# Graph attention in two layers on one core: the first layer's sum of all projected rows by 16 additions on GpSimd and two products with ones, in place of 32 f32 products on TensorE

## The chip, the cores and the metric

One core of one Trainium2 chip runs the kernel. The metric is the time of one execution in microseconds (us) of device time, the median of several runs. Engines are named as the profile names them: PE is TensorE's matmul side and PEld its weight loads, DVE is VectorE, ACT is ScalarE, POOL is GpSimd, SP is SyncE.

## The reference

4096 rows x of 128 f32 values and a sparse 0/1 matrix `adj` of 4096 x 4096 (int32) go through two graph attention layers, each ahead of its addition to x normalised and cut at zero:

```python
# layer 0
H = relu(layernorm(x)) @ W_fc + b_fc
scores = (H @ w_att[:d])[:, None] + (H @ w_att[d:])[None, :] + b_att
alpha = softmax(where(adj > 0, scores, -1e9), axis=1)
x = x + alpha @ H
# layer 1: 4 heads of 32 columns
h = relu(layernorm(x)) @ W
e = leaky_relu(si[:, :, None] + sj.T[None, :, :])
attn = softmax(where(adj > 0, e, -9e15), axis=-1)
x = x + (gamma * layernorm(attn @ h) + beta)
```

A row of `adj` without any one in it gets the same weight for every column, so its output is the mean of all 4096 rows of H. That is what the sum of all projected rows is for: `alpha @ H` of such a row is that sum divided by 4096. The second layer needs the sum of its own h for the same reason.

## The kernel before, in words

The 4096 rows lie as 32 blocks of 128 rows on the partitions, two blocks to a tile `t` (16 tiles). `hx` (128 x 32 x 136, f32) holds the projected rows, columns 0 to 127 the row itself, the columns behind it the two attention terms.

**Projection of layer 0, tile by tile.** PE turns the normalised rows (`flip`, L1388), ACT copies the turned tile out of PSUM (L615), PE projects it (`project`, L1394), and DVE scales two blocks and adds the bias into `hx` (`scaled`, L849; its first operand is in PSUM, the bias row `bias0` and the scale `rstd` in SBUF); the second instruction of a tile raises `h0_made`. After tiles 3, 7 and 11 DVE also compares a quarter of the first adjacency rows (`compare`, L844, 128 x 2048 int32 in SBUF).

**The maximum of the attention terms.** DVE reduces one column of `hx` (L863), PE turns the result into one row (L1427), DVE reduces that (L866, raises `max_one`), PE spreads the value with a product with ones (L1436), DVE takes it (L868), ACT makes the weights `wj` with Exp (L632).

**The sum of the projected rows.** `add_columns(c)` (L1431) multiplies a matrix of ones with the four blocks of chunk `c` (8 chunks), all 32 products accumulating in one PSUM region `ps_colsum`; each f32 product of 128 x 128 stands as two matmuls in the trace. PE's order is: the row of L1427, chunk 0 of the sum, the product of L1436, then chunks 1 to 7. `colsum_read` counts the chunks.

**The operand of the aggregation.** For each chunk DVE multiplies the rows with `wj` in place (`scale_rows`, L885, after `colsum_read` of that chunk, since it overwrites what PE sums), ACT casts to bf16 (L638), DVE subtracts (L892), ACT casts the rest (L643), DVE makes the lowest part (L898, raises `v0_made`). Three comparisons of L844 stand between the chunks. In step 8 DVE copies the sum from PSUM to `hsum0` (L912).

**The aggregation.** PE turns masks (`turn`, L1410) and multiplies adjacency blocks with `v0` (`aggregate`, L1452, 32 matmuls of 388 columns a block). The first four blocks go chunk by chunk as `v0_made` comes; after that PE runs through the other 28, with the second layer's projection between them. POOL's queue in this stage runs `keep_rows` (L521, L524, L527) and sums the second layer's rows into `colsum` (L536), after a wait for `cent_made`, at 77.6 us.

**Memory.** `colsum` is the first 128 columns of the array `bd` (128 x 256 f32), which is not otherwise used until the second layer's exponentials. Layer 1, after 271 us, is a stream of matmuls (L1530) with comparisons on ACT and DVE.

POOL's order before: constants, the clearing of `colsum` at 1.8 us, the wait for `beta`, two loads of `xb` (L531, at 13.8 us), then `keep_rows`.

Of the kernel before, what the change touches and what calls it, by code (L numbers as in the profile page):

```python
# [22 lines left out]
def gnn_two_layers(nc, x, adj, w_fc, b_fc, w_att, b_att, w1, a1, gamma, beta, out):  # L23
# [9 lines left out]
    ALU = mybir.AluOpType  # L33
# [3 lines left out]
    N, D = x.shape  # L37
    P = 128
    NB = N // P
    NT = NB // 2  # L40
# [23 lines left out]
    with ctx:  # L64
# [3 lines left out]
        def sem(name):  # L68
            return ctx.enter_context(nc.semaphore(name))
# [22 lines left out]
        hx = sb("hx", [P, NB, E1], f32)  # L92
# [19 lines left out]
        CH = 4  # L112
        NCH = NB // CH
# [23 lines left out]
        ident, ones = spare[:, 0:P], spare[:, P:2 * P]  # L137
# [15 lines left out]
        bd = sb("bd", [P, HEADS, NB, 2], f32)  # L153
# [7 lines left out]
        max4 = sb("max4", [P, HEADS], f32)  # L161
        diag4 = sb("diag4", [HEADS, HEADS], f32)

        colsum = bd[:, :, :, :].rearrange("p h j k -> p (h j k)")[:, 0:D]

        t_a = cent[:, 0, :].rearrange("p (h b) -> p h b", b=NB)
# [22 lines left out]
        ps_colsum = ps[:, 6 * BANK + P:6 * BANK + P + D]  # L189
# [21 lines left out]
        h0_made = sem("h0_made")  # L211
# [70 lines left out]
        o_bias_made = sem("o_bias_made")  # L282
        o_x1 = [sem(f"o_x1_{k}") for k in range(2)]
        beta_in = sem("beta_in")
        x1_beta = sem("x1_beta")
        o_norm = sem("o_norm")
        o_gam = sem("o_gam")
# [26 lines left out]
        def flat(ap):  # L314
            return ap.rearrange("p a c -> p (a c)")
# [187 lines left out]
        def _(pool):  # L503
# [7 lines left out]
                nc.gpsimd.affine_select(out=m[:, :], in_=m[:, :], compare_op=ALU.not_equal, fill=1.0,  # L511
                                        base=0, pattern=[[-1, P]], channel_multiplier=1).then_inc(consts, 1)

            nc.gpsimd.memset(colsum[:, :], 0.0).then_inc(colsum_steps, 1)
            pool.wait_ge(colsum_steps, 1)

            def keep_rows(s):

# [10 lines left out]
            pool.wait_ge(beta_in, 16)  # L529
            for s in range(2):  # L530
                pool.dma_start(flat(xb[:, s]), x_v[:, s]).then_inc(xb_in[s], 16)  # L531
            for s in range(NT):
                keep_rows(s)
                pool.wait_ge(h1_made, 2 * s + 2)
                for B in (2 * s, 2 * s + 1):
                    nc.gpsimd.tensor_tensor(colsum[:, :], colsum[:, :], row(hx, B, slice(0, D)), ALU.add)\  # L536
                        .then_inc(colsum_steps, 1)
                    pool.wait_ge(colsum_steps, B + 2)
# [264 lines left out]
        def _(dve):  # L803
# [77 lines left out]
            nc.vector.memset(v0[:, :, W0 - 1:W0], 1.0).then_inc(one_made, 1)  # L881
            def scale_rows(c):
                js = slice(c * CH, (c + 1) * CH)
                dve.wait_ge(colsum_read, c + 1)
                nc.vector.tensor_tensor(hx[:, js, 0:C0], hx[:, js, 0:C0],  # L885
                                        wj[:, js].unsqueeze(2).to_broadcast([P, CH, C0]), ALU.mult)\
                    .then_inc(v0_scaled, 1)
# [15 lines left out]
            for k in range(NCH + 2):  # L903
                if k < NCH:
                    scale_rows(k)
                if 1 <= k < NCH + 1:
                    take_high(k - 1)
                if k >= 2:
                    make_low(k - 2)
                if k == NCH:  # L910
                    dve.wait_ge(colsum_read, NCH)
                    nc.vector.tensor_copy(hsum0[:, :], ps_colsum).then_inc(hsum_read, 1)  # L912
                if 1 <= k < 4:
                    compare(1, k)
# [459 lines left out]
        def _(pe):  # L1374
# [23 lines left out]
            def turn(B, halves=(0, 1)):  # L1398

                for hf in halves:  # L1400
                    n = 2 * B + hf
                    t, q = B // 2, 2 * (B % 2) + hf
                    if q == 0:
                        pe.wait_ge(masked_act, t + 1)
                    else:
                        pe.wait_ge(masked, t * len(DVE_Q) + DVE_Q.index(q) + 1)
                    if n >= 2:
                        pe.wait_ge(adj_kept, n - 1)
                    for a in range(NT // 2):
                        last = nc.tensor.transpose(ps_words[hf][:, a * P:(a + 1) * P],  # L1410
                                                   mask_words[q][:, a * P:(a + 1) * P], ident_h[:, :])
                    last.then_inc(transposed, 1)
# [3 lines left out]
            for t in range(NT + 1):  # L1416
# [6 lines left out]
                if t == 10:  # L1423
# [2 lines left out]
            pe.wait_ge(max_part, 1)  # L1426
            nc.tensor.matmul(ps[0:1, 5 * BANK:5 * BANK + P], small[:, 0:1], ident[:, :],  # L1427
                             start=True, stop=True).then_inc(max_row, 1)
            def add_columns(c):
                for B in range(c * CH, (c + 1) * CH):  # L1430
                    last = nc.tensor.matmul(ps_colsum, ones[:, :], hx[:, B, 0:D], start=(B == 0), stop=(B == NB - 1))  # L1431
                last.then_inc(colsum_read, 1)

            add_columns(0)
            pe.wait_ge(max_one, 1)
            nc.tensor.matmul(ps[:, 7 * BANK:7 * BANK + 1], ones[0:1, :], small[0:1, 2:3],  # L1436
                             start=True, stop=True).then_inc(max_all, 1)

            for c in range(1, NCH):
                add_columns(c)  # L1440

            def aggregate(B, chunks=range(NCH)):

# [28 lines left out]
            for c in range(NCH):  # L1472
                if c == 4:
                    aggregate(2, range(4))
                if c == 5:
                    aggregate(3, range(5))
                for B in range(2 if c < 4 else 3 if c < 5 else 4):
                    aggregate(B, [c])
                if c == 0:
                    turn(2, [1])  # L1480
                if c == 1:
                    turn(3, [0])
                if c == 2:
                    turn(3, [1])
            pe.wait_ge(hsum_read, 1)
            for t in range(2, NT + 3):
                s = t - 3
# [142 lines left out]
```

## Time and profile before

| | |
|---|---|
| median of 3 runs | 674.35 us (672.95 to 675.8) |
| profiled execution, its own time | 674.07 us |
| its span, first to last instruction | 672.3 us |
| mean granted TensorE clock | 0.979 |
| PE busy in the span | 611.2 us (91%) |
| DVE busy | 552.7 us (82%) |
| ACT busy | 503.4 us (75%) |
| POOL busy | 169.1 us (25%) |

The span is cut into stages by what PE does: projection to 38 us, the hand-over with the sum of rows to 54 us, the aggregation to 256 us, a second hand-over to 271 us, layer 1 to the end. Busy shares are averages over these stages; a stage's bound is read from the chain of waits and from the timelines of that stage. Times in the timelines are us from the start of the span; a row that merges several instructions has their number behind an x, and the time in square brackets is how long the engine was idle before, with what ended it.

### The profile page before, as it was taken

The numbers are of one execution on the slowest core, as the hardware profiler recorded it, in microseconds if no ns is written. First come the engines' busy times: TensorE is split into PE (matmuls) and PEld (weight loads), VectorE is DVE, ScalarE is ACT, GpSimd is POOL, SyncE is SP. The second block draws the span as 40 slices with busy tenths as digits, with TensorE's granted clock in tenths as the row PEclk, the third lists the DMA queues.
The fourth block names the chain that finished last, engine by engine and source line by source line (L and its number), as shares of the span: only waits on it lengthen the run. The fifth ranks groups of instructions, "written<-read, shape, count | busy, mean of one in ns | idle before, by whom it ended". The sixth has DMA issues, their size and how long they took to land.

```text
span 672.3 us, 22434 instructions
## 1 busy us (share of the span) xinstructions
PE 611.2 (91%) x9998; PEld 531.5 (79%) x9998; DVE 552.7 (82%) x950; ACT 503.4 (75%) x446; POOL 169.1 (25%) x216
## 2 busy tenths in 40 slices
PE   0799999999999995799999999999999999999980
PEld 0775666666666663799999999999999999999970
DVE  4886765654665567998999999999999999999987
ACT  0785554555464558699899999799998899997942
POOL 1000022211322223221432333332324223412220
PEclk9999999999999997899999999999999999999995
DMA  6875699899899710686786884895895877868863
GB/s 220 338 277 208 230 421 385 317 350 365 318 336 344 278 64 24 155 162 132 179 169 157 157 166 122 159 191 127 168 180 129 166 151 170 167 140 175 169 156 105
DMA packets 31711, 138.31 MB, mean 206 GB/s; under 512 B 3840, under 2 KB 8832, under 8 KB 22144
## 3 DMA queue, kind: packets, MB, share of 16 engines
q0 software_dynamic: 15360, 54.53, 41.3%
q1 hardware_dynamic: 15248, 81.93, 32.2%
q8 instruction: 79, 1.29, 0.8%
q10 hardware_dynamic: 1008, 0.43, 0.3%
q14 instruction: 16, 0.13, 0.0%
HBM read 82.28 MB, written 4.26 MB: 129 GB/s over the span
## 4 chain that ended last, share of the span: by engine, by line
PE 59%; DVE 23%; ACT 8%; DMA 4%; issue 4%; SPq 0%; DVEq 0%; ACTq 0%
PE ps L1530 29%; PE ps L1452 23%; DVE arena_a L935 5%; ACT arena_a L698 4%; PE ps L1410 4%; DMA arena_a<-adjT 3%; DVE arena_a L925 2%; DVE arena_b L1132 2%; PE ps L1394 2%; ACT arena_b L698 2%; DMA arena_b<-in_x_dram 2%; DVE arena_b L935 1%; DVE arena_b L1120 1%; DVE cent_hT L1198 1%; DVE arena_a L1120 1%
## 5 line engine op out<-in xcount | busy, mean ns | idle before, releaser
L1530 PE MATMUL ps<-arena_b,arena_a 128*128 128x99 bf16 x6144 | 290.1, 208 | 9.6 <-DVE arena_a L935 4.4
L1530 PEld LDWEIGHTS ps<-arena_b,arena_a 128*128 128x128 fp8e4 x6144 | 279.9, 98 | 13.8 <-issue 5.5
L698 ACT ACTIVATE arena_a<-arena_a,nsj 128x2048 int8<-128x2048 f32 x130 | 249.7, 1992 | 15.2 <-PE ps L1530 15.1
L1452 PE MATMUL ps<-arena_b,adjT 128*128 128x388 bf16 x1024 | 174.4, 327 | 1.5 <-DVE arena_b L898 1.5
L1452 PEld LDWEIGHTS ps<-arena_b,adjT 128*128 128x128 fp8e4 x1024 | 99.0, 97 | 67.8 <-issue 1.8
L596 ACT ACTIVATE adjT<-ps 128x1024 uint16<-128x1024 uint16 x64 | 62.4, 1020 | 92.8 <-PE ps L1410 92.7
L935 DVE TENSOR_TENSOR arena_a<-arena_a,adjT 128x1024 uint32<-128x1024 uint32 x96 | 116.9, 1228 | 12.2 <-ACT arena_a L698 7.3
L543 POOL DMA_DIRECT2D arena_a<-adjT x80 | 78.2, 978 | 136.4 <-PE ps L1530 136.4
L1530 PE MATMUL ps<-arena_b 128*128 128x99 bf16 x2048 | 101.0, 207 | 1.6 <-issue 1.2
L1530 PEld LDWEIGHTS ps<-arena_b 128*128 128x128 fp8e4 x2048 | 94.3, 97 | 2.3 <-issue 1.7
L698 ACT ACTIVATE arena_b<-arena_a,nsj 128x2048 int8<-128x2048 f32 x48 | 92.4, 1991 | 0.0
L925 DVE TENSOR_SCALAR arena_a<-arena_a,nsj 128x2048 int8<-128x2048 f32 x62 | 79.7, 1285 | 3.1 <-PE ps L1530 3.1
L844 DVE TENSOR_SCALAR arena_a<-arena_a 128x2048 fp8e4<-128x2048 int32 x48 | 58.1, 1213 | 3.5 <-DMA arena_a<-in_adj_dram 3.5
L1011 DVE RECIPROCAL rstd<-std 128x2 f32<-128x2 f32 x16 | 2.7, 166 | 61.7 <-ACT std L668 55.3
L935 DVE TENSOR_TENSOR arena_b<-arena_b,adjT 128x1024 uint32<-128x1024 uint32 x32 | 39.1, 1221 | 2.0 <-DVE arena_b L925 0.5
L536 POOL TENSOR_TENSOR bd<-bd,hx 128x128 f32<-128x128 f32 x32 | 14.7, 459 | 91.4 <-ACT hx L687 83.7
L1410 PEld LDWEIGHTS ps<-ident_h,arena_a 128*128 128x128 f16 x512 | 31.4, 98 | 5.5 <-DVE arena_a L844 1.4
L1410 PE MATMUL ps<-ident_h,arena_a 128*128 128x128 f16 x512 | 34.3, 219 | 1.1 <-ACT adjT L596 1.1
L604 ACT ACTIVATE arena_a<-arena_a,columns 128x2048 fp8e4<-128x2048 int32 x16 | 32.1, 2006 | 1.3 <-DMA arena_a<-in_adj_dram 1.3
L543 POOL DMA_DIRECT2D arena_b<-adjT x16 | 18.1, 1130 | 59.6 <-PE ps L1530 59.6
L1132 DVE TENSOR_REDUCE arena_b<-ps 128x132 f32<-128x396 f32 x64 | 31.2, 559 | 0.0
L521 POOL TENSOR_TENSOR arena_b<-arena_b,late 128x256 f32<-128x256 f32 x16 | 11.6, 727 | 63.8 <-DVE cent_hT L1018 62.6
(161 smaller groups left out, 477.6 us busy)
## 6 DMA issues: line engine op xcount, KB each, us to landing
arena_a<-in_adj_dram SPq DMA_DIRECT2D x64, 1024.0 KB, 7.3
arena_a<-adjT POOLq DMA_DIRECT2D x80, 512.0 KB, 6.2
arena_a<-si_rows SPq DMA_DIRECT2D x8, 1024.0 KB, 4.5
arena_b<-adjT POOLq DMA_DIRECT2D x16, 512.0 KB, 5.5
arena_b<-in_x_dram SPq DMA_DIRECT2D x4, 512.0 KB, 7.6
arena_b<-in_x_dram POOLq DMA_DIRECT2D x16, 128.0 KB, 6.2
x_rows<-arena_b POOLq DMA_DIRECT2D x16, 128.0 KB, 2.8
arena_a<-x_rows SPq DMA_DIRECT2D x2, 1024.0 KB, 5.8
```

The source lines that it names most:

```text
L536: nc.gpsimd.tensor_tensor(colsum[:, :], colsum[:, :], row(hx, B, slice(0, D)), ALU.add)\
L543: pool.dma_start(unit_u16[slot(u)], adj_word[:, n, g * HALF:(g + 1) * HALF], accum_op=ALU.add).then_inc(rest_in[slot(u)], 16)
L596: nc.scalar.activation(to, of, ACT.Copy, scale=KEEP, bias=KEEP_HALVES if q else KEEP_SIGNS).then_inc(adj_kept, 1)
L604: nc.scalar.activation(mask[0], stage[0], ACT.Sign, bias=neg_half[:, :], saturate=False).then_inc(masked_act, 1)
L698: return nc.scalar.activation(unit_i8[slot(u)][:, :, p], srow[g], ACT.Sign, scale=-1.0, bias=nsj[:, h, 2 * n + p:2 * n + p + 1])
L844: nc.vector.tensor_scalar(mask[q], stage[q], 0.0, -0.5, ALU.is_gt, ALU.add, saturate=False).then_inc(masked, 1)
L925: nc.vector.tensor_scalar(unit_i8[slot(u)][:, :, 1], srow[g], nsj[:, h, j:j + 1], float(ONE), ALU.is_gt, ALU.mult).then_inc(cmp_dve, 1)
L935: nc.vector.tensor_tensor(unit_u32[slot(u)], unit_u32[slot(u)], adjacency(g, jj, k), ALU.bitwise_and).then_inc(q_made, 1)
L1132: nc.vector.tensor_reduce(res[:, 2 * n:2 * n + 2].rearrange("p a b c -> p (a b) c"), ps_acc[:, n, 0:4 * W1].rearrange("p (a s c) -> p a c ...
L1410: last = nc.tensor.transpose(ps_words[hf][:, a * P:(a + 1) * P], mask_words[q][:, a * P:(a + 1) * P], ident_h[:, :])
L1452: last = nc.tensor.matmul(ps_l0[s % 2][B % 2], adj_f8[:, J // 2, B * P:(B + 1) * P, J % 2], v0[:, J, :], start=(J == 0), stop=(J == NB - 1))
L1530: return nc.tensor.matmul(ps_acc[:, n // 2, at:at + W1], unit_f8[slot(u)][:, n * P:(n + 1) * P, p], v1[:, group].rearrange("q s c -> q (s ...
```

## The change

GpSimd adds each tile of `hx` (128 x 2 x 128 f32) to `pair_sum`, which is the whole of `bd`, as soon as DVE has made that tile: 16 additions, each waiting for `h0_made` and for the addition before it. The 32 products of `add_columns` leave PE's queue; in their place two products of ones with the two halves of `pair_sum` stand behind chunk 3 of the first aggregated blocks. DVE's `scale_rows(c)` waits for the addition of that chunk's second tile instead of for the products. `colsum` is cleared by GpSimd after those two products have read `pair_sum`, in place of at the start.

```diff
--- before.py
+++ after.py
@@ -161,6 +161,7 @@
         max4 = sb("max4", [P, HEADS], f32)
         diag4 = sb("diag4", [HEADS, HEADS], f32)
 
+        pair_sum = bd[:, :, :, :].rearrange("p h j k -> p (h j k)").rearrange("p (k d) -> p k d", d=D)
         colsum = bd[:, :, :, :].rearrange("p h j k -> p (h j k)")[:, 0:D]
 
         t_a = cent[:, 0, :].rearrange("p (h b) -> p h b", b=NB)
@@ -282,6 +283,7 @@
         o_bias_made = sem("o_bias_made")
         o_x1 = [sem(f"o_x1_{k}") for k in range(2)]
         beta_in = sem("beta_in")
+        pair_steps = sem("pair_steps")
         x1_beta = sem("x1_beta")
         o_norm = sem("o_norm")
         o_gam = sem("o_gam")
@@ -511,8 +513,7 @@
                 nc.gpsimd.affine_select(out=m[:, :], in_=m[:, :], compare_op=ALU.not_equal, fill=1.0,
                                         base=0, pattern=[[-1, P]], channel_multiplier=1).then_inc(consts, 1)
 
-            nc.gpsimd.memset(colsum[:, :], 0.0).then_inc(colsum_steps, 1)
-            pool.wait_ge(colsum_steps, 1)
+            nc.gpsimd.memset(pair_sum[:, :, :], 0.0).then_inc(pair_steps, 1)
 
             def keep_rows(s):
 
@@ -529,6 +530,14 @@
             pool.wait_ge(beta_in, 16)
             for s in range(2):
                 pool.dma_start(flat(xb[:, s]), x_v[:, s]).then_inc(xb_in[s], 16)
+            for t in range(NT):
+                pool.wait_ge(h0_made, t + 1)
+                pool.wait_ge(pair_steps, t + 1)
+                nc.gpsimd.tensor_tensor(pair_sum[:, :, :], pair_sum[:, :, :], hx[:, 2 * t:2 * t + 2, 0:D], ALU.add)\
+                    .then_inc(pair_steps, 1)
+            pool.wait_ge(colsum_read, 1)
+            nc.gpsimd.memset(colsum[:, :], 0.0).then_inc(colsum_steps, 1)
+            pool.wait_ge(colsum_steps, 1)
             for s in range(NT):
                 keep_rows(s)
                 pool.wait_ge(h1_made, 2 * s + 2)
@@ -881,7 +890,7 @@
             nc.vector.memset(v0[:, :, W0 - 1:W0], 1.0).then_inc(one_made, 1)
             def scale_rows(c):
                 js = slice(c * CH, (c + 1) * CH)
-                dve.wait_ge(colsum_read, c + 1)
+                dve.wait_ge(pair_steps, 1 + (c + 1) * (CH // 2))
                 nc.vector.tensor_tensor(hx[:, js, 0:C0], hx[:, js, 0:C0],
                                         wj[:, js].unsqueeze(2).to_broadcast([P, CH, C0]), ALU.mult)\
                     .then_inc(v0_scaled, 1)
@@ -908,7 +917,7 @@
                 if k >= 2:
                     make_low(k - 2)
                 if k == NCH:
-                    dve.wait_ge(colsum_read, NCH)
+                    dve.wait_ge(colsum_read, 1)
                     nc.vector.tensor_copy(hsum0[:, :], ps_colsum).then_inc(hsum_read, 1)
                 if 1 <= k < 4:
                     compare(1, k)
@@ -1426,18 +1435,9 @@
             pe.wait_ge(max_part, 1)
             nc.tensor.matmul(ps[0:1, 5 * BANK:5 * BANK + P], small[:, 0:1], ident[:, :],
                              start=True, stop=True).then_inc(max_row, 1)
-            def add_columns(c):
-                for B in range(c * CH, (c + 1) * CH):
-                    last = nc.tensor.matmul(ps_colsum, ones[:, :], hx[:, B, 0:D], start=(B == 0), stop=(B == NB - 1))
-                last.then_inc(colsum_read, 1)
-
-            add_columns(0)
             pe.wait_ge(max_one, 1)
             nc.tensor.matmul(ps[:, 7 * BANK:7 * BANK + 1], ones[0:1, :], small[0:1, 2:3],
                              start=True, stop=True).then_inc(max_all, 1)
-
-            for c in range(1, NCH):
-                add_columns(c)
 
             def aggregate(B, chunks=range(NCH)):
 
@@ -1482,6 +1482,11 @@
                     turn(3, [0])
                 if c == 2:
                     turn(3, [1])
+                if c == 3:
+                    pe.wait_ge(pair_steps, NT + 1)
+                    for k in range(2):
+                        last = nc.tensor.matmul(ps_colsum, ones[:, :], pair_sum[:, k, :], start=(k == 0), stop=(k == 1))
+                    last.then_inc(colsum_read, 1)
             pe.wait_ge(hsum_read, 1)
             for t in range(2, NT + 3):
                 s = t - 3
```

## Rows read from the trace of the kernel before

**Rows 1.** Busy time by engine in three stretches (us, then each engine).
```profile
41.08:54.12 13.04, 11.52 (x106) 9.53 (x106) 12.94 (x19) 10.69 (x17) 0.00 (x0) 1.00 0.77 281
54.12:71.18 17.06, 17.06 (x104) 9.96 (x103) 7.74 (x15) 5.64 (x7) 0.00 (x0) 1.00 0.36 126
71.18:255.60 184.42, 183.35 (x1427) 121.61 (x1426) 114.79 (x314) 101.86 (x131) 43.24 (x68) 1.00 0.81 311
```

**Rows 2.** The chain that ended last, its pieces in time (start, us, what).
```profile
38.68 1.09 PE ps L1431 x8
```

**Rows 3.** Timeline of PE (start, us, what, idle before).
```profile
39.70 0.38 PE L1436 MATMUL ps<-small,spare 1*128 1x1 f32 x2
40.01 6.52 PE L1431 MATMUL ps<-hx,spare 128*128 128x128 f32 x56
...
46.81 1.49 PE L1452 MATMUL ps<-arena_b,adjT 128*128 128x388 bf16 x8
...
49.24 1.48 PE L1452 MATMUL ps<-arena_b,adjT 128*128 128x388 bf16 x8 [0.49 <-DVE arena_b L898]
...
52.19 1.48 PE L1452 MATMUL ps<-arena_b,adjT 128*128 128x388 bf16 x8 [1.03 <-DVE arena_b L898]
```

**Rows 4.** Timeline of DVE from 36 us on.
```profile
37.39 0.61 DVE L849 SCALAR_TENSOR_TENSOR hx<-ps,rstd,arena_d 128x130 f32<-128x130 f32 x2 [0.16 <-PE ps L1394]
...
38.16 0.24 DVE L864 TENSOR_SCALAR fac<-hx,columns 128x32 f32<-128x32 f32 x1
38.72 0.28 DVE L866 TENSOR_REDUCE small<-ps 1x1 f32<-1x128 f32 x1 [0.32 <-PE ps L1427]
...
45.45 0.69 DVE L898 TENSOR_TENSOR arena_b<-hx,arena_b 128x516 bf16<-128x516 f32 x1
...
59.90 0.28 DVE L912 COPY spare<-ps 128x128 f32<-128x128 f32 x1
```

**Rows 5.** Timeline of ACT, the small exponential behind its table load.
```profile
39.73 0.20 ACT L630 ACTIVATE columns<-columns 128x1 f32<-128x1 f32 x1
```

**Rows 6.** Instructions of L849: durations min/median/max, starts; then what they waited for.
```profile
L849 DVE SCALAR_TENSOR_TENSOR hx<-ps,rstd,arena_d x32: 341/345/355, 22.2 to 37.7; 128x130 f32<-128x130 f32 x32
...
  PE ps L1394: 2.8, 7
```

**Rows 7.** The costliest groups, the addition of L521 on POOL.
```profile
L521 POOL TENSOR_TENSOR arena_b<-arena_b,late 128x256 f32<-128x256 f32 x16 | 11.6, 727 | 63.8 <-DVE cent_hT L1018 62.6
```

**Rows 8.** Timeline of DVE before 37 us, the first and last of three L844.
```profile
26.49 1.22 DVE L844 TENSOR_SCALAR arena_a<-arena_a 128x2048 fp8e4<-128x2048 int32 x1
...
34.07 1.22 DVE L844 TENSOR_SCALAR arena_a<-arena_a 128x2048 fp8e4<-128x2048 int32 x1
```

**Rows 9.** Timeline of all engines around one addition on POOL.
```profile
182.03 0.73 POOL L521 TENSOR_TENSOR arena_b<-arena_b,late 128x256 f32<-128x256 f32 x1
182.04 0.15 DVE L955 TENSOR_SCALAR lone<-ps 128x2 f32<-128x2 f32 x1
182.16 0.61 DVE L960 TENSOR_TENSOR small<-late,fac 128x2 f32<-128x2 f32 x1
182.69 1.21 DVE L844 TENSOR_SCALAR arena_a<-arena_a 128x2048 fp8e4<-128x2048 int32 x1
183.05 0.98 POOL L524 DMA_DIRECT2D x_rows<-arena_b  x1 [0.30 <-POOL arena_b L521]
```

**Rows 10.** All instructions of L960 in the aggregation: durations min/median/max in ns.
```profile
L960 DVE TENSOR_TENSOR small<-late,fac x16: 161/612/624, 71.1 to 256.8; 128x2 f32<-128x2 f32 x16
```

**Rows 11.** Stretches of 4 us where PE pauses; the column after POOL is PEclk.
```profile
256.00:260.00 4.00, 1.14 (x8) 0.72 (x7) 3.79 (x12) 3.12 (x7) 1.66 (x4) 1.00 0.00 0
260.00:264.00 4.00, 1.74 (x6) 1.15 (x6) 3.43 (x9) 3.74 (x7) 2.81 (x5) 0.70 0.13 48
...
272.00:276.00 4.00, 4.00 (x59) 4.00 (x57) 3.23 (x11) 1.17 (x3) 0.00 (x0) 0.59 0.57 233
```

**Rows 12.** Timeline of PE, its first long stream after those pauses.
```profile
271.11 7.78 PE L1530 MATMUL ps<-arena_b,arena_a 128*128 128x99 bf16 x128 [3.21 <-DVE arena_b L1184]
```

## The prediction

> **What bounds the kernel now.** I read the busy time by stretch first. From 54.12 us PE is busy for the whole of 17.06 us, and from 71.18 to 255.60 us for 183.35 of 184.42: whatever moves PE's place at 54 us moves the end by as much, and nothing else in those stages matters. From 41.08 to 54.12 it is DVE that is full, 12.94 of 13.04 us, with PE at 11.52 [rows 1]. So the 7.7 us of sums of rows are to be judged by where they stand in that hand-over, not by their length.
>
> Then the chain of waits. Only one piece of L1431 is on it: the first eight matmuls, 1.09 us at 38.68 [rows 2]. The timeline of PE says why. The other 56 take 6.52 us from 40.01, and the first aggregation starts behind them at 46.81; but the two next chunks find PE idle for 0.49 and 1.03 us, each time until DVE's L898 [rows 3]. PE finishes the sums early enough to wait for DVE twice before 54 us. The 56 matmuls are hidden; the first eight are not, since they stand ahead of the product L1436 that the maximum needs. DVE had that product's input at 38.72 + 0.28 = 39.00 [rows 4], PE came to it at 39.70 [rows 3].
>
> **The change, part by part.**
>
> *Removed, chunk 0 of the sum.* L1436 can start some 0.05 us after 39.00, so at 39.05 instead of 39.70: minus 0.65 us. The maximum, then DVE's chain of `scale_rows`, L892, L898, all come earlier by that. What is late next is ScalarE: its small exponential behind the table load ends at 39.73 + 0.20 = 39.93 [rows 5], and the weights' Exp cannot start before. Today that Exp waits for L1436, 39.70 + 0.38 = 40.08 [rows 3], so on ScalarE's side at least 0.15 is gained. On DVE's side four small instructions and two fills stand between the maximum and `scale_rows(0)` and cover the Exp. So I take 0.65; the other bound is 0.15.
>
> *Removed, chunks 1 to 7.* Cost nothing today, give nothing: DVE's L898 of chunk 0 ends at 45.45 + 0.69 = 46.14 [rows 4], and PE starts aggregating at 46.81 [rows 3]. Those 0.7 us are taken up by the two idle times behind it.
>
> *Added, 16 additions of 128 x 256 f32 on POOL.* The nearest row is L521, the same shape: 727 ns [rows 7]. POOL is empty here. The tiles come between 22.2 + 0.6 and 37.39 + 0.61 = 38.0 us [rows 4, 6], 15.2 us for 15 more tiles, about 1.0 us each, so an addition of 0.73 plus some 0.1 for its wait keeps pace, and the last ends near 39. `scale_rows(0)` needs two of them at some 40.4; the last is needed only by chunk 7, more than 12 us later (seven chunks of three DVE steps like L898's, 0.69 us before overlap [rows 4]). The new waits of DVE are passed long before: cost 0. Without that cover (additions of 2 us and more) they would count.
>
> *Added, what the additions do to DVE.* This is the unknown. Rows show that POOL and DVE can exclude each other. L960, two inputs in SBUF and two elements, takes 0.61 us when it begins at 182.16 beside L521 (182.03 to 182.76) and ends just with it; alone it takes 161 ns [rows 9, 10]. L955, which reads PSUM, passes beside the same addition in 0.15 us. The other way round, POOL's L524 takes 0.98 us beside L844 (182.69 to 183.90) [rows 9], so L844 excludes POOL too. Three L844 stand in the stretch of the additions, the first at 26.49, the last at 34.07 [rows 8]. Each can be held by what is left of one addition, at most 0.73, in the mean 0.36. I laid 16 additions beside them: the first L844 starts ahead of its tile's addition and holds POOL instead; the second and third are held by about 0.3 each. DVE has 2.8 us of idle time ahead of L849, all waits for PE [rows 6], but only 0.16 of it behind the third L844 [rows 4]. So only the third reaches the end of the projection: 0.35 less 0.16, some 0.2. The last two additions, pushed to 38 to 39.7 us, can hold the small L864 at 38.16 [rows 4] that stands ahead of L866: another 0.2. Together plus 0.4 (my estimate). Bounds: 0, and 3 x 0.73 for L844 with three small instructions behind the projection held as long, 4.4.
>
> The Trainium skill ("SBUF — State Buffer", section "Who interferes with whom") speaks against the change here: GpSimd and VectorE share a port pair, an exclusive lock held for a whole instruction, taken by VectorE instructions with two SBUF inputs or in a two-port mode. The trace agrees (0.61 against 0.161 us).
>
> *Added, two products of ones behind chunk 3.* Four matmuls at 6.52 / 56 = 0.116 us [rows 3]: plus 0.47 us. They stand where PE is the bound, 54.12 to 71.18 [rows 1], so all of it counts; the switch between f32 and bf16 could add 0.1 or so. DVE reads their result only at 59.90 [rows 4], near 4 us after they are done, so that wait costs nothing. The clearing of `colsum` on POOL, now behind them, is at 56 us at the latest; `keep_rows` behind it in POOL's queue waits until after 77 us anyway (62.6 us of idle ahead of its first addition [rows 7]). POOL's two loads of `xb` stay ahead of the additions and SP's queue is not touched.
>
> *Changed, PE's rest.* Without the 56 matmuls PE does almost nothing between 39.4 and 45.7 us but one `turn` of 0.6. A similar pause in this trace: with 1.14 us of work in 4 from 256 us and 1.74 in the next 4, the granted clock goes to 0.70 in 260 to 264, that is from 2.4 to 1.2 GHz inside it. The stream that begins at 271.11 still has 0.59 in 272 to 276 [rows 11, 12]; at 0.5 until the return and 1 after it, that puts the return at 275.3, 4.2 us after the stream began. So I expect the first aggregated blocks at 1.2 GHz. Starting at 45.7 instead of 46.81, PE has about 6 us until DVE's third chunk; it needs 2 x 1.49 and two turns of 0.6 there, 4.2 us at full clock. With the clock back after 4.2 us it loses about 2.1, which just fits into 6: cost 0. If it came back only at the third chunk, cost 0.7 (the rival below).
>
> *Sum.* -0.65 + 0.4 + 0.47 + 0 = +0.2 us, against the profiled execution's 674.07 us: 674.3. That execution was 0.3 under the median of 674.35, so in terms of the median **674.6 us**. A measurement of this kernel can tell about 0.5%, 3.4 us, from no change; the runs shown spread over 2.9 us by themselves. This is within it.
>
> **The rivals.**
>
> *The additions hold L849 too (slower).* L849 reads `ps` in PSUM but its bias row and scale in SBUF. If its SBUF operand needs what POOL has, each of the 16 additions stands in DVE's way: 16 x 0.73 = 11.7 us, less the 2.8 us that DVE idles there [rows 6]: +8.9. Place: the projection, 22 to 38 us; it decides as soon as the 2.8 us are used up. 674.35 - 0.65 + 0.47 + 8.9 = 683.1 us. For it: the held L960 shows what a second operand in SBUF costs. Against it: L960 has both tensors in SBUF; L955 reads PSUM and was not held [rows 9]. Chance 0.07.
>
> *The additions are slower than L521 and run into the chunks.* If they took 1.4 us in place of 0.73, the last would end near 45, and some five of DVE's two-input instructions from 40.5 on would be held by up to 0.7 each: +3.5, 678 us. Against it: L521's 16 instances average 727 ns at this very shape [rows 7]. Chance 0.04.
>
> *The clock comes back late.* The fall as above, the return not after 4.2 but after 6 to 7 us: chunks 0 and 1 with their turns wholly at 1.2 GHz take 8.4 us, chunk 2 starts 0.7 or more late, at most 2. 675.3 us. For it: the pause is as long as the one in [rows 11]. Against it: PE had a full stream here before the pause, and in that row the return was quicker. Chance 0.2. The Trainium skill ("TensorE: Matmul & The Clock Gate", section "What's actually happening") has it that the slow clock is the default and sustained activity releases it; the trace agrees in the fall and the return.
>
> *The sums did bound PE (faster).* If PE's place at 54 us hung on the end of L1431, up to 7.7 us would come back, less 0.47: 667.1. Against it: PE idles twice for DVE behind them [rows 3] and DVE is full [rows 1]. Some part of it, over 3.4 us, 0.04.
>
> **How the numbers follow.** Forecast (within 1 us of 674.6) 0.65, late clock 0.2, L849 held 0.07, slow additions 0.04, sums bounding 0.04. The first two lie within 0.5%: same 0.85. Slower 0.11, faster 0.04. The range takes the forecast with its bounds that are not far out (-0.25 with no hold; +2.4 with all three L844 held in full and the late clock) and the runs' own spread: 672.6 to 677.2. What is left out are the three last cases, 0.15, and a little of the tails.
>
> **What the profile after would show.** L1436 near 39.1 to 39.5 instead of 39.70; no L1431, four matmuls of it near 55 to 56 us; 16 POOL additions of some 0.73 us from 22.8 to under 40; the second and third L844 longer than 1.22; L849 still 345 ns at the median; a granted clock under 1 between 42 and 50 us and L1452 at about 2.8 us for eight in chunk 0; chunk 3 at 53.4 to 54.3 and the end of the first four blocks at 71.0 to 72. The forecast is wrong if L849's median rises, if DVE waits for POOL after 40.5, or if 54 us moves by more than 2.

## The result, and the profile after

The changed kernel takes 671.21 us (median of 4 runs, 670.57 to 671.54), the kernel before 674.75 (4 runs): a ratio of 0.9949, 95% interval 0.9926 to 0.9973. I had forecast 674.6 in a range from 672.6 to 677.2, with 0.04 for faster. The time lies below the range, and the sign I gave least to is the one that came.

The start of the page of the kernel after: its span fell by 2.8 us, PE has 60 matmuls fewer (9998 before).

```profile
span 669.5 us, 22347 instructions
...
PE 603.6 (90%) x9938; PEld 523.7 (78%) x9938; DVE 553.5 (83%) x950; ACT 503.3 (75%) x446; POOL 183.9 (27%) x233
```

**The stage that was changed gained nothing.** Here is the timeline of PE of the kernel after, to be laid against [rows 3] and, for the long stream, the end of the second row of [rows 1] at 71.18:

```profile
37.64 1.06 PE L1419 MATMUL ps<-ident_h,arena_a 128*128 128x128 f16 x16
...
39.51 0.38 PE L1439 MATMUL ps<-small,spare 1*128 1x1 f32 x2 [0.37 <-DVE small L875]
...
46.09 2.75 PE L1452 MATMUL ps<-arena_b,adjT 128*128 128x388 bf16 x8 [3.96 <-DVE arena_b L907]
...
49.17 1.48 PE L1452 MATMUL ps<-arena_b,adjT 128*128 128x388 bf16 x8
...
52.00 1.48 PE L1452 MATMUL ps<-arena_b,adjT 128*128 128x388 bf16 x8 [0.90 <-DVE arena_b L907]
...
53.81 1.48 PE L1452 MATMUL ps<-arena_b,adjT 128*128 128x388 bf16 x8
55.13 0.60 PE L1488 MATMUL ps<-bd,spare 128*128 128x128 f32 x4
...
71.43 1.05 PE L1419 MATMUL ps<-ident_h,arena_a 128*128 128x128 f16 x16
```

PE's first matmul of all stands 0.25 us later in this trace (19.41 against 19.16), and 71.43 is 0.25 later than 71.18. That equality is in part an accident of the two traces. Early in the projection the f32 matmuls go over from 0.64 us a pair to 0.38, which I take for the return of the clock, and in the kernel after they do so 1.1 us earlier (the first pair of 0.38 is at 25.47, before at 26.57). PE's second turn of masks, the row at 37.64 above, is a mark behind that. From it to 71 us the kernel before takes 33.99 us and the changed one 33.79. These are the rows of the kernel before that I measure against, and the first fast pair in each kernel, L1388 before and L1397 after:

```profile
26.57 0.38 PE L1388 MATMUL ps<-spare,arena_b 128*128 128x128 f32 x2
...
37.19 1.06 PE L1410 MATMUL ps<-ident_h,arena_a 128*128 128x128 f16 x16
...
54.01 17.33 PE L1452 MATMUL ps<-arena_b,adjT 128*128 128x388 bf16 x104
```
```profile
25.47 0.38 PE L1397 MATMUL ps<-spare,arena_b 128*128 128x128 f32 x2
```

The eight matmuls of chunk 0 take 2.75 us in place of 1.49, chunk 1 is at 1.48 again, and chunk 2 still waits for DVE. The windows of the same stretch show PE's pause and the granted clock (the column after POOL): 0.50 in the pause, 0.65 in the next 4 us, 1.00 after. That is 1.2 GHz, then 2.4 again.

```profile
42.00:46.00 4.00, 0.13 (x3) 0.00 (x0) 3.90 (x7) 3.56 (x8) 0.00 (x0) 0.50 0.41 100
46.00:50.00 4.00, 3.91 (x22) 2.23 (x23) 4.00 (x6) 2.79 (x5) 0.00 (x0) 0.65 0.96 371
50.00:54.00 4.00, 3.10 (x30) 2.10 (x29) 4.00 (x8) 3.63 (x7) 0.00 (x0) 1.00 0.98 367
```

POOL's timeline: 14 of the additions run back to back to 40.1, and the clearing of `colsum` comes at 55.80, 22 us ahead of `keep_rows`.

```profile
25.61 14.45 POOL L536 TENSOR_TENSOR bd<-bd,hx 128x256 f32<-128x256 f32 x14 [0.56 <-DVE hx L858]
55.80 0.20 POOL L539 MEMSET bd<- 128x128 f32 x1 [15.75 <-PE ps L1488]
```

DVE's timeline shows what they hold: the second and third comparison take 1.76 us in place of 1.22 [rows 8], and the small instruction ahead of the row maximum 0.61 in place of 0.24 [rows 4]. L858, the old L849, is as long as before.

```profile
29.95 1.76 DVE L853 TENSOR_SCALAR arena_a<-arena_a 128x2048 fp8e4<-128x2048 int32 x1
...
34.23 1.76 DVE L853 TENSOR_SCALAR arena_a<-arena_a 128x2048 fp8e4<-128x2048 int32 x1
...
38.62 0.61 DVE L873 TENSOR_SCALAR fac<-hx,columns 128x32 f32<-128x32 f32 x1
```

**The time came out of layer 1, which the change does not touch.** DVE sums PSUM once per half head, eight times. The first and the last of these stand in DVE's timeline of the kernel before at

```profile
319.74 3.90 DVE L1132 TENSOR_REDUCE arena_b<-ps 128x132 f32<-128x396 f32 x8
```
```profile
650.54 2.95 DVE L1132 TENSOR_REDUCE arena_b<-ps 128x132 f32<-128x396 f32 x6
```

(this view ends after six of the last eight) and in that of the kernel after at

```profile
319.99 3.90 DVE L1141 TENSOR_REDUCE arena_b<-ps 128x132 f32<-128x396 f32 x8
```
```profile
647.77 3.90 DVE L1141 TENSOR_REDUCE arena_b<-ps 128x132 f32<-128x396 f32 x8
```

From the one to the other are 330.80 us before and 327.78 after. These 3.0 us are more than the 2.8 by which the span fell. From 71 to 320 us the two traces lie 0.25 apart without a change, and what follows the start of the last sum is equally long to 0.03. I call this distance "layer 1" below. It tells the kernels apart more sharply than the total, but each value comes from one profiled execution.

PE's timeline of the kernel before shows what is missing after. In three of the four heads PE waits for an addition that POOL's DMA makes (L543, `arena_a<-adjT`). Some 8.3 to 8.6 us later, and in the first head too, it stops once more, in the middle of a group of 32 matmuls where the code has no wait:

```profile
425.11 3.03 PE L1530 MATMUL ps<-arena_b,arena_a 128*128 128x99 bf16 x64 [0.67 <-DMA arena_a<-adjT]
...
433.72 0.56 PE L1530 MATMUL ps<-arena_b 128*128 128x99 bf16 x9 [0.28 <-issue]
```

The first comes again at 519.8 and 614.4, the second at 338.9, 528.1 and 622.7. In the kernel after PE runs through the same place:

```profile
418.33 8.62 PE L1535 MATMUL ps<-arena_b,arena_a 128*128 128x99 bf16 x185
426.78 1.60 PE L1535 MATMUL ps<-arena_b 128*128 128x99 bf16 x32
```

A stop inside a group that waits for nothing visible points at the queue that brings instructions. In the page of the kernel before it is a queue of its own among the DMA queues (packets, MB, share of 16 engines), beside POOL's:

```profile
q0 software_dynamic: 15360, 54.53, 41.3%
...
q8 instruction: 79, 1.29, 0.8%
```

1.29 MB in 79 packets is 16 KB a packet. PE has 19,996 instructions in this trace (9998 matmuls and as many weight loads), and some 200 more that only wait for semaphores, which is 64 bytes each and 256 to a packet. In layer 1 of this trace PE starts 254 matmuls and weight loads between two packets in the mean. The median gap between arrivals there is 5.7 us. The packets at 336.5, 431.3, 525.5 and 620.3 come 7.25 to 10.25 us behind the one before, and some 2.4 us after each of them PE goes on from a stop. The length of a gap alone doesn't decide: the changed kernel has one of 8.4 us (417.7 to 426.1) and no stop. In the window from 418 to 426 us, while POOL's first addition of the half head is in flight (issued at 419.03, PE waits for it until 425.11), the kernel before has a packet of q8:

```profile
q0 software_dynamic: 290, 1.07, 72.2%
q8 instruction: 1, 0.02, 0.7%
```

and the kernel after has none:

```profile
q0 software_dynamic: 307, 1.13, 76.1%
q14 instruction: 1, 0.01, 0.3%
```

0.7% of 16 engines over 8 us is 0.9 us of one engine, near the 0.67 us for which PE waits for that addition. So theory F: the change takes 120 instructions out of PE's queue (30 f32 products of two matmuls and two weight loads), with that it moves every packet border in layer 1, and the borders before fell badly. The rival G: something of the change itself, the additions or the shorter hand-over, makes layer 1 faster.

### The profile page after: what moved, and what is told of

It is laid out like the page before. It is cut to its first block, busy times and chain, and to the rows that moved or that the text cites. A ratio compares the mean times of both kernels' runs of the same rounds, so it can differ in the third digit from the quotient of the medians.

```text
span 669.5 us, 22347 instructions
## 1 busy us (share of the span) xinstructions
PE 603.6 (90%) x9938; PEld 523.7 (78%) x9938; DVE 553.5 (83%) x950; ACT 503.3 (75%) x446; POOL 183.9 (27%) x233
## 4 chain that ended last, share of the span: by engine, by line
PE 55%; DVE 28%; ACT 9%; issue 4%; DMA 3%; POOL 0%; SPq 0%; DVEq 0%; ACTq 0%; POOLq 0%
PE ps L1535 25%; PE ps L1452 23%; DVE arena_a L944 6%; ACT arena_a L707 5%; PE ps L1419 4%; DVE arena_a L934 3%; DVE arena_b L1141 3%; ACT arena_b L707 2%; PE ps L1403 2%; DMA arena_b<-in_x_dram 2%; DVE arena_a L1129 1%; DVE arena_b L944 1%; DVE arena_a L853 1%; DMA arena_a<-adjT 1%; DVE cent_hT L1207 1%
## 5 line engine op out<-in xcount | busy, mean ns | idle before, releaser
L552 POOL DMA_DIRECT2D arena_a<-adjT x80 | 80.0, 1000 | 137.4 <-PE ps L1535 137.4
L552 POOL DMA_DIRECT2D arena_b<-adjT x16 | 15.6, 974 | 55.5 <-PE ps L1535 55.5
L1397 PE MATMUL ps<-spare,arena_b 128*128 128x128 f32 x32 | 7.1, 316 | 19.4 <-DVE arena_b L840 19.4
```

The source lines that it names most:

```text
L552: pool.dma_start(unit_u16[slot(u)], adj_word[:, n, g * HALF:(g + 1) * HALF], accum_op=ALU.add).then_inc(rest_in[slot(u)], 16)
```

## The experiments

In the first run the number of PE's instructions alone is changed. An instruction that waits for a semaphore long raised does no work, and PE idles until 19 us; two such waits are packed into one instruction, so that 136 need 272. The pages bear this out: q8 brings 78 packets in the changed kernel and 79 in run 3, which has 512 such waits and so 256 instructions more.

**1. The kernel before, plus 136 instructions.** 256 minus 120: each border falls where it falls in the changed kernel.

```diff
         def _(pe):
             pe.wait_ge(consts, 5)
+            for _ in range(272):
+                pe.wait_ge(consts, 5)
```

> The kernel before, with 136 instructions that only wait for a semaphore already raised, at the head of PE's queue, where PE idles for 17 us. The change takes 120 instructions out of PE's queue ahead of layer 1 (30 f32 products of 4 instructions); PE's instructions arrive in packets of 16 KB, of which I count one for 256 instructions, and 136 more puts every later instruction at the same place in its packet as 120 fewer. Theory F (the gain is the place of the packet borders in layer 1): the four stalls of PE inside a group of matmuls near 338.9, 433.7, 528.1 and 622.7 us and the three waits for the additions of the adjacency near 425, 520 and 614 are gone, 671.0 to 672.5 us. Rival G (the gain comes from the additions on GpSimd or from the shorter hand-over): none of these is in this kernel, 674.2 to 675.2 us.

670.32 us against 675.03 for the kernel before on the same chip, ratio 0.9932 (0.9917 to 0.9946), a little below what F expected. Layer 1 takes 327.79 us, to 0.01 what the changed kernel takes. No stop inside a group is left, nor a wait for an addition where there were three; one of 0.25 us stands at 362, where the changed kernel has one of 0.46. The remaining 1 us lies before 71 us: in this trace the f32 matmuls at the start go over to their faster pace 2.6 us earlier than in that of the kernel before (the first pair of 0.38 us is at 24.01 instead of 26.57), which no edit explains. Rival G isn't needed for the gain: there is nothing of the change in this kernel. Run 2 shows that it doesn't suffice either.

**2. The changed kernel, plus 120 instructions.** The same loop with 240.

> The changed kernel with 120 such waiting instructions at the head of PE's queue, which restores the number of PE's instructions ahead of layer 1. Theory F: the stalls of the kernel before come back, 673.7 to 675.2 us, by stages of layer 1 as long as before (46.75, 47.45, 46.98, 46.95 us where the changed kernel has 46.15, 46.17, 46.42, 46.35). Rival G: 671.0 to 671.6 us.

675.25 us, ratio 1.0006 (0.9996 to 1.0015): the gain is gone. Layer 1 takes 331.51. PE's timeline of this run has both kinds of stop back, at the same places of the head:

```profile
426.13 3.03 PE L1537 MATMUL ps<-arena_b,arena_a 128*128 128x99 bf16 x64 [0.63 <-DMA arena_a<-adjT]
434.80 0.56 PE L1537 MATMUL ps<-arena_b 128*128 128x99 bf16 x9 [0.34 <-issue]
```

This is also the fair measure of the change by itself: with the borders where they were it costs 0.2 us by the medians, -0.3 to +1.0 by the interval.

**3. The changed kernel, plus 256 instructions.** A whole packet; the loop with 512.

> The changed kernel with 256 waiting instructions at the head of PE's queue: a whole packet more, every later instruction at the same place in its packet. Theory F: as the changed kernel, 671.0 to 671.8 us, no stalls inside groups. If the waiting instructions themselves cost or shift something (a third possibility, which would spoil the other two runs), it is slower than the run with 120 of them or near it, 673 or more. Rival G: 671.0 to 671.6 us, so this run only tells the third possibility apart.

681.38 us, far outside. The first row of PE's timeline says why: at some 0.11 us each the 256 instructions outlast PE's idle time, and its first matmul starts 10.4 us late.

```profile
29.83 1.08 PE L1399 MATMUL ps<-spare,arena_b 128*128 128x128 f32 x4 [29.83 <-issue]
```

So the total tells nothing here. Layer 1 does: 327.77 us, the changed kernel's to 0.01, although everything comes 10 us later. Neither 136 instructions nor 120 reach the end of PE's idle time (from the first at 1.9 us, 136 times 0.11 leads to 17), so runs 1 and 2 are not touched by this.

**4. Chunk 0 of the sum behind the product with the maximum.** My first term alone, in the kernel before:

```diff
-            add_columns(0)
             pe.wait_ge(max_one, 1)
...
-            for c in range(1, NCH):
+            for c in range(NCH):
                 add_columns(c)
```

> The kernel before with chunk 0 of the sum moved behind the product with the maximum (L1436) in PE's queue; the number of PE's instructions ahead of layer 1 is unchanged. My prediction's first term: the maximum and DVE's chain come 0.6 us earlier, PE's long stream from 54 us too, and with the stalls of layer 1 as before the time is 673.8 to 674.4 us. If the hand-over were the source of the gain (rival G's second half), 671 to 672.5 us.

674.35 us, ratio 0.9992 (0.9983 to 1.0001). From PE's second turn of masks to the end of the first four blocks it takes 33.56 us (36.17 to 69.73), the kernel before 33.99: minus 0.43. L1435 starts the full 0.65 earlier against that turn. ScalarE's Exp now follows its own small exponential at once, but it isn't last: it ends at 39.16, and `scale_rows(0)` (L885) starts at 39.63. DVE waits for L1431 there, the sums of chunk 0, which have only been moved and which it may not overwrite before PE has read them. These 0.26 us of waiting belong to this run; the changed kernel has no such products.

```profile
38.71 0.20 ACT L630 ACTIVATE columns<-columns 128x1 f32<-128x1 f32 x1
38.82 0.34 ACT L632 ACTIVATE wj<-hx,columns 128x32 f32<-128x32 f32 x1
```
```profile
39.63 1.49 DVE L885 TENSOR_TENSOR hx<-hx,wj 128x516 f32<-128x516 f32 x2 [0.26 <-PE ps L1431]
```

Layer 1 takes 331.67 us, with the waits and stops of the kernel before, as F says.

**5. The kernel before, plus 64 instructions.** A place between; the loop with 128.

> The kernel before with 64 waiting instructions at the head of PE's queue. Theory F: the packet borders come 32 matmuls, 1.4 us, earlier than in the kernel before. The packet that arrived at 422.0 us there, inside the flight of the addition issued at 419.0, would arrive near 420.6, still inside it: the waits for the additions near 425, 519 and 614 us stay. Whether the later, delayed packet (431.3 there) still starves PE I can't say. 672.5 to 675.0 us, and layer 1 from its first sum to its last longer than 328.5 us. If the mere presence of waiting instructions made the kernel faster (not their number), 670.3 us as with 136.

My number missed: 670.81 us, ratio 0.9947 (0.9928 to 0.9965), layer 1 328.60. I had moved the packet by the time of 32 matmuls, 1.4 us, and expected it inside the flight. In the second head it came 5.2 us after DVE's sum in place of 8.0, just behind the issue of the addition at 5.0, and that wait is gone from the second head on. One wait for an addition (1.18 us, at 552.55) stands elsewhere. The time at which a packet is asked for is not simply PE's place; what sets it I did not find out. The mere presence of waiting instructions isn't the answer, since 120 of them make the changed kernel slower.

**6. The price of the clock.** The changed kernel with 30 f32 products of constants where PE pauses, and 136 waiting instructions, 256 more together:

```diff
                              start=True, stop=True).then_inc(max_all, 1)
+            for k in range(30):
+                nc.tensor.matmul(ps[:, 3 * BANK:3 * BANK + P], ones[:, :], ident[:, :], start=True, stop=True)
```

> The changed kernel with 30 f32 products of constants on PE behind L1439, where it idles, into a PSUM bank read by nobody, and 136 waiting instructions at the head of its queue, so that the number of instructions ahead of layer 1 is that of the changed kernel plus 256. PE stays busy through 42 to 46 us and its clock should stay at 2.4 GHz, with the first eight matmuls of L1452 at 1.49 in place of 2.75 us. My prediction: the fall costs nothing, since chunk 2 waits for DVE anyway: 670.8 to 671.6 us, the third chunk no earlier against PE's turn of the masks than in the changed kernel. If the fall costs what the rival said, 0.7 us less: 670.5. Theory F in any case: layer 1 as in the changed kernel, 327.8 us from the first of its sums to the last.

670.88 us, ratio 0.9946 (0.9928 to 0.9964). Its windows show PE busy and the clock at 2.4 GHz throughout:

```profile
42.00:46.00 4.00, 4.00 (x38) 4.00 (x38) 4.00 (x6) 3.14 (x6) 0.00 (x0) 1.00 0.35 86
```

Chunk 3 starts 16.18 us after PE's second turn of masks; in the changed kernel, with the fall, 16.17 (53.81 less 37.64). Here the fall costs nothing. Layer 1: 327.68.

**7. The additions alone.** The kernel before, its products kept, and the 16 additions beside them:

```diff
+            for t in range(NT):
+                pool.wait_ge(h0_made, t + 1)
+                pool.wait_ge(pair_steps, t + 1)
+                nc.gpsimd.tensor_tensor(pair_sum[:, :, :], pair_sum[:, :, :], hx[:, 2 * t:2 * t + 2, 0:D], ALU.add)\
+                    .then_inc(pair_steps, 1)
...
                 dve.wait_ge(colsum_read, c + 1)
+                dve.wait_ge(pair_steps, 1 + (c + 1) * (CH // 2))
```

> The kernel before with the 16 additions on GpSimd beside the 32 products, which stay; the additions' result is not used, DVE waits for both. PE's instructions are unchanged. This prices what the additions do to DVE: in the changed kernel two comparisons took 1.76 in place of 1.22 us and L873 0.61 in place of 0.24. Expected: PE's second turn of masks 0.7 us later than in the kernel before at the same return of the clock, 675.3 to 676.2 us. If GpSimd made anything faster (rival G), below 674.

674.81 us against 674.15, ratio 1.0013 (0.9999 to 1.0026). The median is 0.5 under my span of numbers, which I had set against another batch's kernel before; the difference, 0.66 us, is what was expected. DVE's timeline:

```profile
29.49 1.74 DVE L853 TENSOR_SCALAR arena_a<-arena_a 128x2048 fp8e4<-128x2048 int32 x1
...
33.76 1.75 DVE L853 TENSOR_SCALAR arena_a<-arena_a 128x2048 fp8e4<-128x2048 int32 x1
...
38.13 0.61 DVE L873 TENSOR_SCALAR fac<-hx,columns 128x32 f32<-128x32 f32 x1
```

From PE's wait behind the first comparison to its second turn of masks, a distance free of the clock's start, it takes 9.62 us (27.54 to 37.16). In the kernel before it is 8.91, in run 4 8.90, in the changed kernel 9.64. So the additions cost 0.7 us on the path, all of it ahead of that turn: from the turn to 71 us this run takes 33.99 us, as the kernel before.

**8. The two edits that need no GpSimd**, runs 1 and 4 together.

> The two edits together that gained without GpSimd: chunk 0 of the sum behind the product with the maximum, and 136 waiting instructions at the head of PE's queue. If they add up, 0.4 us under the 670.3 of the padding alone: 669.6 to 670.3 us, faster than both kernels of the case. If the two were not independent, 670.3 or more.

669.83 us, ratio 0.9932 (0.9914 to 0.9950): as expected by sum, 1.4 us under the changed kernel's median and 4.3 under the kernel before. Its distance to run 1 is within the spread between batches. Layer 1: 327.82.

**9 and 10. Two more places of the borders**, the changed kernel with 64 and with 96 instructions.

> The changed kernel with 64 waiting instructions at the head of PE's queue. In the runs so far the time of layer 1 goes with the arrival of PE's instruction packets, counted from DVE's first sum of the second head: 5.05 and 3.8 us after it is fast, 6.6 and 8.0 is slow. With 64 more the packets of the changed kernel (3.8 and 12.3) come 1.4 us earlier, 2.4 and 10.9, with none between 5 and 10. Theory F: fast, 670.5 to 672.0 us, no stall inside a group of matmuls. If any number of waiting instructions but 0 and 120 were fast by chance, this run says nothing against it.

671.67 us, ratio 0.9953 (0.9937 to 0.9970), layer 1 328.30. Fast as expected; but two short stops (0.27 and 0.41 us) are there, which I had ruled out, and the packet that I expected 10.9 us after DVE's sum comes at 9.3 to 9.7.

> The changed kernel with 96 waiting instructions, between the fast 64 and the slow 120 of the same kernel. By the same count the packets come at 1.7 and 10.2 us, the second at the edge of the first addition's flight. Theory F gives no sharp number here: 671 to 675 us, with the waits for the additions back if the packet falls before 10 us, and the late packet behind it. It is to show where the edge is.

673.16 us, ratio 0.9972 (0.9962 to 0.9983), layer 1 329.65: in between, and a stop comes in every head, but a wait for an addition in the last alone.

Here are all runs by PE's instructions ahead of layer 1, as the number more than in the kernel before, modulo 256:

```
more instructions   layer 1, us                                kernels
  0                 330.80  331.51  331.67  330.07             before, run 2, run 4, run 7
 64                 328.60                                     run 5
136                 327.78  327.79  327.77  327.68  327.82     after, runs 1, 3, 6, 8
200                 328.30                                     run 9
232                 329.65                                     run 10
```

One number orders kernels that differ in everything else the change does. The best place is 2.3 to 4.0 us better than the worst, and the kernel before had the worst of the five. What makes the four kernels at 0 differ by 1.6 us among themselves is open.

The packets themselves sort the runs too. Count from DVE's first sum of a head: POOL's first addition is issued 5.0 us after it, and PE needs it at 10.4. In the five kernels at 136 the packets stand at 3.5 to 4.4 and at 12.3 to 12.5 us in every head, none between. In all twelve runs a packet stands between 5.4 and 8.6 us in 16 heads, and in 14 of them PE then waits for the addition. One stands at 9.3 to 9.7 in 9 heads, and none of these has that wait, but 7 have the stop. In the other 23 heads neither comes. So the wait goes with a packet early in the addition's flight. With a late packet alone only the stop comes, as in run 9, whose two stops last 0.68 us together while its layer 1 is 0.5 us longer than the changed kernel's.

## Why the prediction was wrong

**The bound.** That PE is the bound from 54 us on and DVE before was right: from the start of chunk 3 to 71 us PE takes 17.17 us before (54.01 to 71.18) and 17.62 after (53.81 to 71.43), longer by the two products alone, and chunk 2 waits for DVE in both.

**Removed, chunk 0 of the sum: 0.65.** Right. In the changed kernel the product with the maximum starts 1.87 us after PE's second turn of masks (39.51 less 37.64), before 2.51. Chunk 3 starts 16.17 us after it (53.81), before 16.82 (54.01): 0.65 less. Run 4 gave 0.43 because it moves chunk 0 and doesn't remove it. That DVE's small instructions cover ScalarE's Exp was right as well.

**Removed, chunks 1 to 7: nothing.** Right for the time they take on PE, and here is the step that failed: "Cost nothing today, give nothing". The work was hidden, its 112 instructions were not. My prediction counted what the removed instructions do and never that they stand in a queue which is itself brought by DMA, past transfers that fill the same 16 engines later. Layer 1 became 3.0 us shorter by it, in these two traces. Run 1 gets the same layer 1 from 136 instructions that do nothing, and run 2 takes it away again with 120.

**What the additions do to DVE: 0.4.** Sized too low: 0.7 in run 7. The holds were as predicted in kind and place: the first comparison free, the second and third held, by 0.54 each where I had 0.3, and L864 by 0.37. I took the second to be hidden; PE's timeline of the kernel after shows a wait of 0.32 for L858 at 32.28 that was not there before. And I let L864 cost 0.2, where it cost nothing: L866 behind it (L875 after) starts 1.53 us after the second turn of masks in both kernels, since it waits for PE's row anyway. The rule of the Trainium skill ("SBUF — State Buffer", section "Who interferes with whom") that VectorE in a two-port mode and GpSimd exclude each other fits the held comparisons, 1.76 in place of 1.22 us. The rival that L849 is held too did not come: this operation, one tensor from PSUM and one in SBUF, ran as long as before beside the additions (median 344 ns, before 345).

**The two products: 0.47.** Measured 0.45 (55.13 to 55.58), so no price of the switch between f32 and bf16 is seen. Nor is a wait of DVE for them.

**The clock: 0.** Right, by a margin that differs from trace to trace. In the changed kernel the clock fell in the pause, came back before chunk 1 and cost nothing (run 6). In run 10 chunk 1 still took 2.01 us in place of 1.48 and chunk 2 came without a wait for DVE, at the same 14.36 us after the second turn of masks.

**The sum: +0.2.** Redone with what the traces show, it is -0.65 + 0.73 + 0.45 = +0.5 us. With the borders held in place, run 2, the medians differ by +0.2, and the interval of -0.3 to +1.0 holds both. The traces of the kernel before and after are level at 71 us all the same, because the faster pace came 1.1 us earlier in the second. Between traces in which PE starts near 19 us that moment differs by up to 3 us (24.01 in run 1, 27.02 in run 10). So the total is no proof of the terms; the distances from the second turn of masks are. The two bounds of the range were added up slightly wrong: without any hold the terms give -0.18 in place of -0.25, and with the three comparisons held in full and the late clock +2.7 in place of +2.4. Neither reaches 671.21.

**The chances.** "Faster" stood for one rival only, that the sums bound PE. It did not come: chunk 2 waits for DVE with and without them. The faster kernel came by a way I had not listed.

What stays open: what each of the two effects of a badly placed border costs, the packet in the flight of an addition and the late packet that starves PE, since at the worst places they come together; and what decides when a packet is asked for. That the packets delay the additions, and that PE's stops are waits for instructions, is argued from arrival times. That the number of instructions does it is shown by the runs.

## What to carry to other kernels

Where a change removes or adds many instructions in a long unrolled queue and the DMA engines are full later on, expect a few us in either direction (here up to 4) that have nothing to do with the change, and measure it with harmless instructions put in where the engine idles, so that the count is as before. A stop of PE inside a group of matmuls, released by nothing, is the sign: look for the instruction queue's packets ahead of it. An edit of 0.1% is worth testing at two or three such counts before its gain is believed; here 136 instructions that do nothing were worth more than the edit. And an experiment that moves work is not one that removes it: in run 4 the moved products held DVE for 0.26 us, which the change doesn't do.

## What the runs showed of the hardware

PE's instructions come in packets of 16 KB, 256 instructions, each mostly 0.9 to 1.0 us of one DMA engine. The median gap between arrivals is 5.7 us in layer 1 of the kernel before. Gaps grow to 10 while POOL's additions keep the engines 72% busy (418 to 426 us), and PE then stops for 0.15 to 0.44 us. An instruction that only waits for a raised semaphore costs PE 0.11 us (28 us for 256 in run 3). A DVE comparison of 1.22 us that begins 0.06 us after a GpSimd addition of 0.73 (29.95 against 29.89) takes 1.76. One that begins at 26.20, 0.14 us before an addition ends, takes 1.22, and the next addition, at 26.48, takes 1.52. At the start of the kernel the f32 matmuls reach their faster pace at a time that differs by up to 3 us between traces in which PE starts near 19 us (24.01 in run 1, 27.02 in run 10).
